# Row operands before the second W quad, a new last product of the first pass, and one W block with a semaphore of its own

### Which function is being tuned?

```python
x = x + tanh(g_xattn) * xattn(layernorm(x), ctx)      # attention, per batch of 16
x = x + tanh(g_ffn) * ffn(layernorm(x))
def ffn(x):                                           # x (16, 256, 2048)
    h = einsum('bsd,nrd->nbsr', x, lora_A)
    lora = einsum('nbsr,nor->bso', h, lora_B * (2 * lora_weights)[:, None, None])
    return einsum('bsd,od->bso', x, W) + bias + lora  # W (2048, 2048)
```

### What does the change do?

Operands 0, 1, 3 and 2 of job 0 are made between the low parts of quad 1's first and later units, while PE finishes the attention's last sums; GpSimd's sums for them move up too. Operands 4 and 6 of job 0 move from after quad 5 to after quad 3, operand 5 from after quad 6 to after quad 4. The transposes of operands 0 to 3 are issued ahead of the W load of quads 6 and 7. Job 15 takes the order of products that job 31 has, with operand 6 in bank b and operand 5, a direct one, last in bank c. Its areas are stored in another order, and W block 1 of quads 10 and 11, loaded last, has its own semaphore, for which PE waits at unit 3 of quad 10.

```diff
-                if job == JOBS - 1 and i >= 5:
+                if job % B == B - 1 and i >= 5:
                     return EV * job + {6: 11 + h, 5: 13 + h}[i]
...
-                return (0, 1, 2, 3, 4, 6, 5) if job == JOBS - 1 else range(NP)
+                return (0, 1, 2, 3, 4, 6, 5) if job % B == B - 1 else range(NP)
+            def bank_of(job, i):
+                return "abcdacb"[i] if job % B == B - 1 else BANK[i]
...
                 normalise(dve, 0)
-                for n in range(NG - 2, NG):
-                    add_piece(dve, n)
-                    sum_stats(dve, n)
+                add_piece(dve, NG - 2)
+                sum_stats(dve, NG - 2)
+                row_low(dve, 0, 0)
+                row_low(dve, 0, 1)
+                add_piece(dve, NG - 1)
+                sum_stats(dve, NG - 1)
+                row_low(dve, 0, 3)
+                row_low(dve, 0, 2)
...
                 def load_w_again():
-                    for at in AREAS:
-                        sp.wait_ge(s_stored[1][2 * at[0] + at[1]], 16 * (B // 2))
-                        load_w_part(sp, 5, 2 * at[0] + at[1])
+                    for blk in (0, 3, 2, 1):
+                        sp.wait_ge(s_stored[1][blk], 16 * (B // 2))
+                        load_w_part(sp, 5, blk, s_w_late if blk == 1 else None)
...
-                for n in (2, 3):
-                    sp.wait_ge(s_unit, 8 * (n - 1))
-                    load_w_pair(sp, n)
+                sp.wait_ge(s_unit, 8)
+                load_w_pair(sp, 2)
...
                 turn_x(0)
+                sp.wait_ge(s_unit, 16)
+                load_w_pair(sp, 3)
                 turn_y(0)
...
-                        store(job - 1, AREAS[3])
+                        store(job - 1, AREAS[2 if job == B else 3])
...
-                        store(job, AREAS[2])
+                        store(job, AREAS[3 if job == B - 1 else 2])
...
-                    if q == 1:
+                    if q == 0:
                         first_sums(0)
+                        second_sum(0)
+                        last_sum(0)
...
-                AT = {2: (0, 1), 3: (3, 2), 5: (4, 6), 6: (5,)}
+                AT = {3: (4, 6), 4: (5,)}
...
+                        if q == 1:
+                            w_first(q)
+                            for i in range(2):
+                                act.wait_ge(s_pt[i], 8 * NG)
+                            for i in (0, 1, 3, 2):
+                                u_high(0, i)
+                            w_rest(q)
...
-                            pe.wait_ge(s_wq_in[q // 2 % 2], 64 * (q // 4 + 1))
+                            pe.wait_ge(s_wq_in[q // 2 % 2], 64 * (q // 4 + 1) - (16 if q in (10, 14) else 0))
...
                         for n in range(4):
+                            if q == 10 and n == 3:
+                                pe.wait_ge(s_w_late, 16)
                             unit(pe, q, n)
```

More of the change, by code:

```diff
@@ L108, in flamingo_kernel @@
         s_wq_in = [sem("s_wq_in0"), sem("s_wq_in1")]
+        s_w_late = sem("s_w_late")
         s_stats2 = sem("s_stats2")
@@ L115, in flamingo_kernel, with load_w_part @@
         w_in = xr[:, :, :, :].rearrange("p s t d -> p s (t d)").rearrange("p s (b t d) -> p s b t d", b=4, t=4)
-        def load_w_part(eng, n, blk):
+        def load_w_part(eng, n, blk, done=None):
             p, h, kk = n // 4, n // 2 % 2, n % 2
@@ L121, in load_w_part @@
             eng.dma_start(w_in[:, n % 2, blk, :, :], w[o0:o0 + CH, d0:d0 + 256].rearrange("(t p) d -> p t d", p=P)
-                          ).then_inc(s_wq_in[n % 2], 16)
+                          ).then_inc(s_wq_in[n % 2] if done is None else done, 16)
         def load_w_pair(eng, n):
@@ L440, in normalise, with row_low @@
                                             ALU.subtract, ALU.mult).then_inc(s_norm, 1)
+            def row_low(dve, job, i):
+                dve.wait_ge(s_uhi, NP * job + LO_ORDER.index(i) + 1)
+                nc.vector.tensor_tensor(un[:, SLOT[i], 1, :], operand(i), un[:, SLOT[i], 0, :],
+                                        ALU.subtract).then_inc(s_ulo, 1)
             def w_first(dve, q):
@@ L1245, in _ @@
                         t_low(q, n)
-                    if q == 1:
+                    if q == 0:
                         first_sums(0)
+                        second_sum(0)
+                        last_sum(0)
                     if q == 2:
                         rstd2_of(B - 1)
-                        second_sum(0)
-                    if q == 3:
-                        last_sum(0)
                 for job in range(B):
@@ L1303, in t_high, with w_first, w_rest @@
                                          ).then_inc(s_whi, 1)
-                def w_quad(q):
+                def w_first(q):
                     w_copy(q)
                     b_high(q, 0, 1, 2)
+                def w_rest(q):
                     b_high(q, 5, 2, 3)
@@ L1341, in _ @@
                     for q in range(8 * p, 8 * p + 8):
-                        if q == 2:
-                            for i in range(2):
-                                act.wait_ge(s_pt[i], 8 * NG)
                         if q == HK:
@@ L1348, in _ @@
                                 act.wait_ge(s_x1_stored[i], 16 * B)
-                        w_quad(q)
+                        if q == 1:
[5 more added lines that the diff above has]
+                            w_rest(q)
+                        else:
+                            w_first(q)
+                            w_rest(q)
                         for i in AT.get(q, ()):
@@ L1372, in row_aggregate @@
                                             ALU.add, ALU.mult).then_inc(s_vare2, 1)
[L1374 to L1377, removed]
                 def evict(job, k):
@@ L1383, in evict @@
                     dve.wait_ge(s_prod, EV * job + k + 1)
-                    bank = banks[BANK[i] + str(h)]
+                    bank = banks[bank_of(job, i) + str(h)]
                     if i in CHAIN:
@@ L1411, in prepare @@
                             for i in ops:
-                                u_low(job, i)
-                AT = {2: (0, 1), 3: (3, 2), 5: (4, 6), 6: (5,)}
+                                row_low(dve, job, i)
+                AT = {3: (4, 6), 4: (5,)}
                 for p in range(2):
@@ L1422, in _ @@
                         for i in AT.get(q, ()):
-                            u_low(0, i)
+                            row_low(dve, 0, i)
                     for b in range(B):
@@ L1445, in product @@
                     elif i >= 5:
-                        pe.wait_ge(s_ev, ev_of(job, i - 4, h))
+                        pe.wait_ge(s_ev, ev_of(job, "bc".index(bank_of(job, i)) + 1, h))
                     elif job > 0:
                         pe.wait_ge(s_ev, ev_of(job - 1, (4, 5, 6, 3)[i], h))
-                    bank = banks[BANK[i] + str(h)]
+                    bank = banks[bank_of(job, i) + str(h)]
                     for k in range(HK):
@@ L1465, in _ @@
                         if q in (8, 9):
-                            pe.wait_ge(s_ev, ev_of(B - 1, q - 3, 1))
+                            pe.wait_ge(s_ev, ev_of(B - 1, 6 if q == 8 else 5, 1))
                         for n in range(4):
+                            if q == 10 and n == 3:
+                                pe.wait_ge(s_w_late, 16)
                             unit(pe, q, n)
```

### What does the profiler show before the change?

One profiled execution on the slowest core, in us unless ns is written; L12 is line 12 of the kernel. 1 busy time (PEld: TensorE's weight loads), 2 busy tenths in 40 slices (PEclk: granted clock), 3 DMA queues, 4 the chain that ended last, 5 costly groups with the idle time before them and its releaser, 6 DMA issues.

```text
span 2210.4 us, 28475 instructions
## 1 busy us (share of the span) xinstructions
PE 2175.2 (98%) x10208; PEld 1015.6 (46%) x10208; DVE 1526.1 (69%) x2705; ACT 903.4 (41%) x1589; POOL 970.9 (44%) x715
## 2 busy tenths in 40 slices
PE   5999999999999999999999999999999999999999
PEld 2444444444444444454444444444444444444444
DVE  6888888888888888885545454554575656565653
ACT  5666777677767777662111111111351111111110
POOL 2112222222122212165544444454587867777776
PEclk8999999999999999999999999999999999999999
DMA  5677778887787777758777776767748676676763
GB/s 172 156 177 175 173 181 187 183 179 174 179 181 182 177 177 170 173 160 248 176 209 188 198 195 196 203 187 202 212 153 238 172 214 177 209 190 203 192 197 100
DMA packets 625100, 409.77 MB, mean 185 GB/s; under 512 B 524864, under 2 KB 542272, under 8 KB 624832
## 3 DMA queue, kind: packets, MB, share of 16 engines
q1 hardware_dynamic: 620352, 391.18, 69.0%
q10 hardware_dynamic: 4608, 16.78, 2.9%
HBM read 181.41 MB, written 100.66 MB: 128 GB/s over the span
## 4 chain that ended last, share of the span: by engine, by line
PE 92%; DVE 2%; issue 2%; ACT 2%; DMA 0%; POOL 0%; ACTq 0%; POOLq 0%; DVEq 0%
PE ps_s L921 21%; PE ps_e L921 14%; PE ps_e L1453 10%; PE ps_e L1455 10%; PE ps_e L1454 10%; PE ps_g L1455 5%; PE ps_g L1454 5%; PE ps_g L1453 5%; PE ps_g L921 3%; PE ps_s L1455 2%; PE ps_s L1454 2%; PE ps_s L1453 2%; DVE uc L421 1%; ACT wc L1295 0%; DMA xr<-in_L_ffn_W 0%
## 5 line engine op out<-in xcount | busy, mean ns | idle before, releaser
L1231 POOL TENSOR_TENSOR xr<-xr,run 128x512 f32<-128x512 f32 x256 | 354.4, 1395 | 313.2 <-DVE run L1387 233.7
L545 POOL TENSOR_TENSOR ul<-u,uh 128x512 f16<-128x512 f32 x128 | 157.7, 1235 | 615.0 <-ACT uh L610 509.6
L1453 PE MATMUL ps_e<-wc,uc 128*128 128x512 f16 x1024 | 388.1, 379 | 2.1 <-DVE wc L429 1.5
L1455 PE MATMUL ps_e<-wc,uc 128*128 128x512 f16 x1024 | 388.1, 379 | 0.0
L1454 PE MATMUL ps_e<-wc,uc 128*128 128x512 f16 x1024 | 388.1, 379 | 0.0
L1326 ACT ACTIVATE un<-u32n 128x512 f16<-128x512 f32 x192 | 115.5, 626 | 504.1 <-DVE u32n L439 215.7
L921 PE MATMUL ps_s<-pt,vh 128*128 128x512 f16 x1024 | 306.4, 381 | 4.5 <-issue 4.5
L1376 DVE TENSOR_TENSOR un<-u32n,un 128x512 f16<-128x512 f32 x192 | 247.6, 1307 | 40.2 <-ACT un L1326 35.8
L629 ACT ACTIVATE pf<-ps_e,nbias,e_scale 128x512 f32<-128x512 f32 x256 | 198.6, 776 | 136.4 <-DVE nbias L768 136.0
L1401 DVE SCALAR_TENSOR_TENSOR xr<-ps_e,a_ffn,xr 128x512 f32<-128x512 f32 x64 | 48.0, 751 | 281.3 <-PE ps_e L1455 264.6
L785 DVE SCALAR_TENSOR_TENSOR pn<-pf,rinv,pn 128x512 f16<-128x512 f32 x256 | 181.0, 748 | 58.9 <-ACT pn L639 54.9
(11 more groups left out here) (155 smaller groups left out, 3640.1 us busy)
## 6 DMA issues: line engine op xcount, KB each, us to landing
xb<-in_x SPq DMA_DIRECT2D x64, 512.0 KB, 5.4
x_scratch<-xb SPq DMA_DIRECT2D x64, 512.0 KB, 4.4
u32n<-x_scratch SPq DMA_DIRECT2D x32, 1024.0 KB, 7.1
xr<-x_scratch SPq DMA_DIRECT2D x64, 512.0 KB, 6.5
acc_scratch<-xr SPq DMA_DIRECT2D x64, 512.0 KB, 5.7
xr<-acc_scratch SPq DMA_DIRECT2D x64, 512.0 KB, 6.9
out<-xr SPq DMA_DIRECT2D x63, 512.0 KB, 4.4
wscan<-in_L_ffn_W ACTq DMA_DIRECT2D x32, 512.0 KB, 4.1
```

What stands on the lines that cost most here:

```text
L545: nc.gpsimd.tensor_tensor(ul[:, ct, cols], u32[:, ct, :], uh[:, ct, cols], ALU.subtract).then_inc(s_ul, 1)
L1231: nc.gpsimd.tensor_tensor(o, o, run[:, h, :], ALU.add).then_inc(s_add, 1)
L1453: nc.tensor.matmul(bank[:, :], hi, wh, start=k == 0, stop=False)
L1455: ins = nc.tensor.matmul(bank[:, :], lo, wh, start=False, stop=k == HK - 1)
```

### How long did it take before?

| What | us |
|---|---|
| median of 3 runs (lowest, highest) | 2209.43 (2209.09, 2210.88) |
| profiled execution, its span | 2212.39, 2210.4 |
| PE / VectorE / ScalarE / GpSimd busy | 2175.2 / 1526.1 / 903.4 / 970.9 |
| VectorE idle between quads 4 and 5 of the first pass, nothing being put between them | 1.19 |
| PE's quad 9: start of the first unit, end of the last | 1585.31, 1590.5 |
| granted TensorE clock in 985 to 995 / in 1585 to 1595 / in 1595 to 1605 | 0.83 / 0.93 / 0.90 |
| a DMA transpose `uc<-un` in 930 to 1010, issue to landing (median) | 4.3 |

### Did it help?

About level: a run takes 0.19% less time than it did.

| | before | after |
|---|---|---|
| median of 13 runs each, us (lowest, highest) | 2210.97 (2208.3, 2213.45) | 2206.91 (2204.61, 2209.12) |
| profiled execution's span, us | 2210.4 | 2205.6 |
| PE busy, us (share) | 2175.2 (98%) | 2173.3 (99%) |

The ratio is 0.9981 with a 95% interval of 0.9974 to 0.9988, so the change makes the kernel about 4.1 us faster (2.7 to 5.7). The median lies inside the range that was forecast, 2202.0 to 2207.4 us. Of the 2.3 us by which it lies above the forecast 2204.6, about 1.5 are in the base: the forecast started from 2209.43, the median of three runs, where 13 give 2210.97. The gain is 0.19%, just under the 0.2% at which the forecast drew its line (0.53 for more, 0.41 for less), and the interval, 0.12 to 0.26%, lies on both sides of it.

The account below looks back on a forecast made before the run. PE was taken to bound the kernel, except in both passes' quads, where it waits for weight operands. Gains of 2.4 us in each pass took 2209.4 to 2204.6 us, range 2202.0 to 2207.4.

Parts of the forecast that it names:

- That VectorE's chain, not PE, sets the products in the first pass, and that the shift reaches the end: First pass's quads: PE waits for VectorE's low parts, 3.23 us before quad 6; PE waits nowhere behind the shifts.
- The term for the early operands: First pass: operands 0, 1, 3 and 2 leave VectorE's chain; net gain 1.7 to 2.7 us, taken as 2.4.
- The 5.0 us that leave the chain: First pass, quads 3 and 4: the two operand pairs' delays beyond a bare boundary of 1.19 us, 2.4 + 2.6 us.
- That operands 4, 6 and 5 only change places: First pass, VectorE's chain: moving these three operands was given no gain or cost of its own.
- The gain of 2.4 us at the start of the second pass: Quads go at VectorE's pace again: its 3.61 us idle before quad 10 falls to the usual 1.19, gaining 2.4 us.
- That PE's wait for the last W block vanishes as the awaited area skips GpSimd's add and PE needs the block 3.9 us later: Second pass, quad 10: the 2.02 us wait goes, by skipping a 1.3 us add and needing the block only at unit 3.
- The sum: Whole kernel: 2209.4 us less 2.4 for the first pass and 2.4 for the second gives 2204.6 us, 0.22% faster.
- The strongest way to a slower time: Quads 6 and 7: transposes waiting for last stores delay the W load some 7 us, giving 2212 us; slower: 0.06.

### Why the prediction came out right, and which of its terms were off

The kernel got 4.1 us faster, from 2210.97 to 2206.91 us (ratio 0.9981, 0.9974 to 0.9988). The main cause is VectorE's chain of low parts in the first pass's quads: with four row operands of the first batch taken out of it and put into the gap beside the attention's last sums, the stretch from PE's first unit behind these sums to its second half-product shrank from 45.05 to 41.38 us. It took 41.31 to 41.39 us in all five traces that had this part and did not hold PE back. That part alone gave a ratio of 0.9980 (0.9972 to 0.9989); the new end of the pass alone gave 0.9995 (0.9986 to 1.0004), which is not clear of no gain.

**That VectorE's chain, not PE, sets the products in the first pass, and that the shift reaches the end.** Right. Behind this stretch and the one from quad 8 to job 16's first product the span left is 583.8 to 583.9 us in every trace. The lower clock that PE showed ahead of the products is no part of it: with a granted clock of 1.00, 0.83 or 0.66 in the same 10 us, the stretch was 45.02 to 45.05 us without this part, and with it 41.38 us at a clock of 1.00 and 41.39 at 0.83. PE's slack is small, though: with the whole change but PE held 3.3 us longer ahead of quad 6, PE also lost 1.6 us to the low clock, and the stretch grew by 2.75 us. VectorE's chain moved by only 0.8 us. There PE set the stretch, once its slack of about 2 us was used up.

**The term for the early operands.** This is the step that was mis-sized. The prediction gave the four operands 5.2 to 6.2 us in their new place, let idle time absorb 2.9, and so had quad 1's rest start 2.3 to 3.3 us later, for a net gain of 2.4. They took 3.9 us, quad 1's rest started 1.06 us later (3.28 against 2.22 us behind PE's first unit), so idle time absorbed 2.8 as forecast, and the stretch gained 3.67. The 5.0 us that leave the chain were right: 5.0 - 1.06, less 0.2 at the next boundary, is what came. The rows that the prediction read for it, 3.09 us for two and 1.65 for one, come from a place where the operation runs beside a busy GpSimd: it took up to 1.75 us there, and 0.68 us in the row of the after trace that starts while GpSimd is idle.

**That operands 4, 6 and 5 only change places.** Right: with them put back the stretch was 41.31 us and the ratio 0.9978 (0.9969 to 0.9987).

**The gain of 2.4 us at the start of the second pass.** The other mis-sized term. The mechanism, that the quads go at VectorE's pace again, is right, and the after trace shows the predicted number, 46.46 to 44.02 us from quad 8 to the first product, with PE's wait gone and VectorE's idle time before quad 10 down from 3.61 to 1.19 us. But the number came from a single profile, in which the clock had fallen to 1.2 GHz behind the wait. In three further profiles of the kernel before it stayed at 2.4 GHz and the stretch took 44.33 to 45.08 us, so that 0.3 to 1.0 us were to be had. With the clock kept the stretch is PE's wait for the last W block plus 42.7 us, but not under the 44.04 of VectorE's chain. So of the 2.4 us seen in the first profile 0.7 are the wait's and 1.7 the low clock's. The mean over the four profiles, 45.1 us, makes the gain 1.1 us, an estimate, as only one of the four had the low clock. The new end of the pass alone was timed at the same 1.1 us (0.05% of 2211), but its interval, 3.1 us faster to 0.9 slower, would allow the 2.4 too. The prediction named the low clock and then treated it as a fixed part of the kernel before.

**That PE's wait for the last W block vanishes as the awaited area skips GpSimd's add and PE needs the block 3.9 us later.** Half right. With all four blocks awaited ahead of quad 10 again PE waited 0.9 us and the stretch stayed at 44.04 us. So the new last product and the new order of areas took 1.1 of the wait's 2.0 us, and the separate semaphore the other 0.9, which VectorE's chain would have hidden: it is worth nothing. Which share the skipped add has, and which the order, was not tried.

**The sum.** 2.4 + 2.4 = 4.8 us was forecast; 3.7 + 1.1 = 4.8 is what the stretches say, and 4.1 (2.7 to 5.7) what the times say. That the total came out right is luck: one term was too small by the 1.3 us that the other was too large.

**The strongest way to a slower time.** It was that the transposes hold back the W load of quads 6 and 7 behind them, by some 7 us. It was issued 1.9 us later behind PE's first unit than before (15.1 against 13.2), and PE's waits ahead of quads 6 and 7 were for VectorE's low parts and not for W. Ahead of quad 4, whose load stands in front of the transposes, PE waited 0.27 us for W where it had not before; why was not tried, and the stretch was VectorE's all the same.

**What stays open.** Why the clock falls behind one wait of 2.0 us and not behind one of 2.3 was not tried. The three further profiles of the kernel before were all taken on one chip, and on which the first was taken is not known, so a difference between chips is not excluded there.

### What carries over to other kernels?

Work taken out of a chain that paces the busiest engine pays, less what it delays in its new place, even where the busiest engine is 98% busy, and only up to that engine's own slack. Price it from rows like those of its new place, above all by what GpSimd does beside it there. A loss that contains a fallen clock has to be seen in several profiles before it is counted: here it was there in one of four. A wait that looks like the thing to remove (here the last block's) may have slack behind it: ask which engine's next row would start earlier.

### What did the runs show of the hardware?

**VectorE's subtraction `un<-u32n,un` of 128x512, with both inputs in SBUF, costs 0.68 to 1.75 us by what GpSimd does.** In the trace after, GpSimd's last sum ends at 960.95, and the subtraction that starts at 961.42 takes 0.68 us; it is GpSimd's next operation, started at 961.52, that takes 1.60 instead of 1.16:

```profile
959.67 1.28 POOL L1232 TENSOR_TENSOR u32n<-u32n 128x512 f32<-128x512 f32 x1
961.52 1.60 POOL L1208 TENSOR_TENSOR wc<-uc,wc 128x512 f16<-128x512 f32 x1 [0.56 <-ACT wc L1317]
```

Over job 0's operands it took between 0.68 and 1.75 us before, with a median of 1.48, and between 0.68 and 1.44 after, with a median of 1.05 (one line's instructions, before and after):

```profile
L1376 DVE TENSOR_TENSOR un<-u32n,un x6: 679/1481/1755, 969.7 to 999.7; 128x512 f16<-128x512 f32 x6
```
```profile
L449 DVE TENSOR_TENSOR un<-u32n,un x6: 677/1049/1444, 956.4 to 985.4; 128x512 f16<-128x512 f32 x6
```

VectorE's operations with one input in PSUM and one in SBUF stay at 0.73 to 0.75 us in the same stretch, whatever GpSimd does. The Trainium skill, page "SBUF — State Buffer", section "SBUF: two separate sides", says that VectorE and GpSimd share a pair of ports as an exclusive lock, taken by a VectorE operation with two SBUF inputs against a GpSimd one that reads SBUF, and that the one that comes second is blocked for the whole instruction. The trace agrees: of the subtraction at 961.42 and GpSimd's operation at 961.52 the later starter is the longer one, 1.60 instead of 1.16 us.

**A wait of PE of about 2 us lowers its clock in some profiles, and its length does not tell in which.** Ahead of quad 10 waits of 2.3, 1.9 and 1.6 us of the kernel before did not, one of 2.02 did (to 1.2 GHz for 2 us or more, some 1.7 us lost in the next two units). Ahead of quad 6 a wait of 3.2 us lowered it in all four profiles of the kernel before, but not in that of the kernel with the new end of the pass alone. With only the early operands a wait of 1.95 us there lowered it in one profile and not in the other; that profile and the one with the wait of 2.3 us come from the same chip.
